# Macaron stack on 8 cores: row loads on ScalarE's queue, constants' conversion later, new turn tables

## The chip, the cores and the metric

The kernel runs on the 8 cores of one Trainium2 chip. Every core works alone on its own rows; no core waits for another. A core has TensorE (PE, matrix products), VectorE (DVE), ScalarE (ACT), GpSimd (POOL) and SyncE (SP, which here only issues DMAs). The metric is the device time in microseconds of the slowest core.

## The reference

Sixteen sequences of 256 tokens with 128 features pass through six residual stages, each behind a layer norm:

```
x = x + 0.5 * _L0_ffn_ref(_layernorm(x), ...)    # ffn0: sigmoid router, 2 of 8 experts, squared relu
x = x + _L0_attn_ref(_layernorm(x), ...)         # attn0: 16 heads, rotary part, null key, causal
x = x + 0.5 * _L0_ffn_ref(_layernorm(x), ...)    # ffn0 again
x = x + 0.5 * _L1_ffn_ref(_layernorm(x), ...)    # ffn1: softmax router, top 2 of 8, relu, biases
x = x + _L1_attn_ref(_layernorm(x), ...)         # attn1: relative position bias, causal
x = x + 0.5 * _L1_ffn_ref(_layernorm(x), ...)    # ffn1 again
```

All products are float32 in the reference.

## The kernel before

**Tiling.** Each core has two sequences, its two streams, s0 and s1. A stream's rows lie in `s.x`, 128 partitions by 2 blocks by 128 features. The two streams are independent of each other, and their stages are interleaved so that one's matrix products can run beside the other's vector work.

**Split products.** A feed-forward product is three products of rounded parts: high by high, low by high and high by low. The weights come from HBM as float32 (`ffn0_up_raw`, `ffn0_down_raw`: 8 chunks of 256 KB in turn up, down, up, down; ffn1 has 8 chunks of 512 KB). ScalarE rounds a chunk to its high part (`split_hi`, L1009), then VectorE subtracts to get the low part in two halves (`split_lo`, L1016 and L1018). For ffn1 GpSimd does the subtraction.

**A feed-forward stage** of a stream: VectorE takes the row statistics and subtracts the mean (L141, L145, L152); TensorE transposes (L173, into the PSUM tile `s_banks`); ScalarE copies the transposed rows to `s_xT` (L180); TensorE multiplies by the gate (L271), ScalarE takes the exponential (L319), VectorE ranks the experts (L425 to L447, ending in `s_wparts`). TensorE transposes these weights (L279), ScalarE copies them (`s_wT`, L326), TensorE spreads them over the partitions (L242, `spread_weights`) and ScalarE copies that (`s_wb`, L309). For each of 8 or 16 steps j, TensorE's `up(j)` makes six products (L232 to L234), VectorE scales them (L384 or L389), ScalarE makes the rounded and the full hidden rows (L338, L343), VectorE or GpSimd subtracts (L399 or L402, L361), and TensorE's `down(j)` makes six products (L256, L257, L262). `up(0)` stands ahead of the transposition of the expert weights on TensorE, and it waits for the low part of the first weight chunk.

**An attention stage:** projection (L534), ScalarE's copy to `s_qkv` (L629), rotary work on GpSimd and VectorE (L717, L785, L788), staging of q and k (L639 to L644, L503), transposes (L545), first scores (L555, L556), row maxima on VectorE (L758), which are placed beside q in two halves (L772 to L776) and transposed (L565) and copied (`s_q2T`, L653), then second scores (L583, L584), the exponential (L672), and the product with the values (L527).

**What sets the order.** Each engine has one in-order program. Every helper above is a generator that yields between its steps, and a table of digits for each engine (`TURNS`) says whose next step is written out: 0 and 1 are the streams, 2 and above the engine's other parts (on VectorE 2 is `prepare`, which makes the tables of relative positions and scales weights, 3 is `split_lo`; on ScalarE 2 and 3 are `split_hi` of ffn0 and of ffn1; on GpSimd 2 is `split_lo` of ffn1; on TensorE 2 is `prepare`). The tables move whole steps, and the waits go with them.

**The start.** SyncE issues all loads: rows of s0 (L1036), the constants in one tile `first` (L1037: the identity, the gate, the expert bias and others), the 8 chunks of ffn0 (L1003), the rows of s1 (L1039), then later constants, attention weights and ffn1. VectorE begins with the constants' conversion (L1105 to L1107: the gate negated, the identity and the spreading matrix `pick` rounded), and only then takes the rows of s0. TensorE waits for both before its first transpose.

Of the kernel before, what the change touches and what calls it, by code (L numbers as in the profile page):

```python
# [11 lines left out]
ALU = mybir.AluOpType  # L12
# [9 lines left out]
P = 128  # L22
D = 128
T = 256
ST = T // P
# [8 lines left out]
WR = WCOPIES * NPARTS * E  # L34
# [41 lines left out]
class Link:  # L76
# [5 lines left out]
    def __call__(self, instruction):  # L82
# [8 lines left out]
        "003300333333333031120002030003130002310002100011111111111011001011000000110001000100000010111111111111111111"  # L91
        "000000100111000000100010001001011100111011101000110011001010100010010111000101010110001010111110001011010011"
        "000111000101000000101101101011001101111111100111011111100011000100001100010010001001001011110010110110111111"
        "10111111"),
    "scalar": (
        "202022202200001200000001030030013103110110111111111113301000001313111111000000000000000000100111101111110111"
        "111101101001000010010000000001101110111101111011000110010000001000100010100011001100010011110011110101110001"
        "011111111111111011100000000000000000000010010111111111110111111111011010010000000010000000011010001100110010"
        "10101111111011111111111111"),
    "gpsimd": (  # L100
        "001000211100000212211111002002022000022121221121111012010001112000100000100101100001011111111111000001111100"
        "0100000001110011111111"),
    "tensor": (
        "000000000100200001000000000100000001010011011101011111111111111111111111101000010000000010001100110001100001"
        "101001010100011011010001110111001111011011111011011010100101000001000100000000000010000110001011111110011111"
        "111101010111100100011101100001000000001000100010000000101001110011000010011101001101010000001011111101101111"
        "111011111001001101110001111111111110000101100001000111001000101100011001010011111001011101110011111011111101"
        "101010101010010000000000000000100100000000010000010010011110101101111100111000101100111110100011111111101111"
# [112 lines left out]
def ffn_pe(nc, pe, s, g, f, n, c):  # L221
# [46 lines left out]
    yield  # L268
    pe.wait_ge(s.xT_ready, n + 1)
# [598 lines left out]
def program(nc, a, out):  # L868

    ctx = ExitStack()  # L870
    with ctx:
# [12 lines left out]
        at, view = 0, {}  # L884
# [329 lines left out]
```

## Time and profile before

| what | value |
|---|---|
| median of 3 runs | 301.65 us (301.4 to 302.17) |
| profiled execution, slowest core | 301.66 us |
| its span, first to last instruction (core 3) | 299.9 us |
| spans of the 8 cores | 296.3 to 299.9 us |
| PE busy / DVE busy / ACT busy / POOL busy | 262.2 / 219.9 / 194.6 / 145.7 us |
| HBM read | 12.36 MB |

The profiled execution lies at the median, and 1.8 us of it are outside the span. Busy times of a whole execution are means over stages with different limits, so the rows further down are read by stretch. A matmul that reads 256 columns starts 0.21 us after the one before it at 1.2 GHz and 0.12 us after it at 2.4 GHz, which the start times in the timeline show.

### The profile page before, as it was taken

The page shows a single profiled execution, that of the slowest core. Times are in us where ns is not written, and L with a number is a line of the kernel's source. Part 1 is how long each engine was busy: PE and PEld are TensorE (multiplying, and loading weights), DVE is VectorE, ACT ScalarE, POOL GpSimd, SP SyncE. Part 2 cuts the span into 40 slices and gives each one's busy share as a digit, 9 for nine tenths or more (in the row PEclk, how much of TensorE's full clock was granted, in tenths as well). Part 3 has the DMA queues.
Part 4 walks back from the last instruction along what each step waited for, and adds up shares of the span by engine and source line. Part 5 has one row for each costly group of instructions (what it writes and reads, how often), then busy time and mean ns, then how long its engine had stood idle before and what let it go on. Part 6 is the DMA issues. An engine that isn't in the chain of part 4 may idle for free.

```text
span 299.9 us, 5922 instructions; the slowest of 8 cores (296.3 to 299.9 us)
## 1 busy us (share of the span) xinstructions
PE 262.2 (87%) x1992; PEld 223.4 (75%) x1992; DVE 219.9 (73%) x776; ACT 194.6 (65%) x397; POOL 145.7 (49%) x186
## 2 busy tenths in 40 slices
PE   0489888868999879889999999968999699999995
PEld 0379778547566669789999998837566378999995
DVE  1698976588744577798789868877975549889673
ACT  1479789755575468588668667427748537669662
POOL 1015057931999615144746885343405306539752
PEclk9999999575555599999999999975555569999999
DMA  5999910000000000000699990000000000000000
GB/s 99 322 300 320 168 25 2 0 2 2 0 3 0 0 2 1 0 2 1 89 125 125 124 104 2 0 0 1 2 0 3 1 0 2 1 2 1 2 17 21
DMA packets 15711, 14.06 MB, mean 47 GB/s; under 512 B 1520, under 2 KB 13632, under 8 KB 15680
## 3 DMA queue, kind: packets, MB, share of 16 engines
q1 hardware_dynamic: 15680, 13.68, 24.9%
q8 instruction: 16, 0.26, 0.4%
q14 instruction: 15, 0.12, 0.2%
HBM read 12.36 MB, written 1.31 MB: 46 GB/s over the span
## 4 chain that ended last, share of the span: by engine, by line
PE 69%; DVE 13%; ACT 8%; issue 3%; POOL 3%; DMA 2%; SPq 0%; DVEq 0%; POOLq 0%; ACTq 0%
PE s_banks L527 8%; PE s_banks L232 7%; PE s_banks L262 6%; PE s_banks L234 6%; PE s_banks L233 6%; PE s_banks L256 6%; PE s_banks L257 6%; PE s_banks L583 4%; DMA ffn_up_raw<-in_up 2%; PE s_banks L534 2%; PE s_banks L242 2%; PE s_banks L555 2%; PE s_banks L556 2%; DVE s_junk L758 2%; PE s_banks L271 2%
## 5 line engine op out<-in xcount | busy, mean ns | idle before, releaser
L361 POOL TENSOR_TENSOR s_h_lo<-s_h,s_h_hi 128x512 fp32r<-128x512 f32 x56 | 75.9, 1369 | 81.2 <-ACT s_h L343 75.6
L338 ACT ACTIVATE s_h_hi<-s_scaled 128x512 fp32r<-128x512 f32 x96 | 60.0, 631 | 16.7 <-DVE s_scaled L389 9.1
L389 DVE SCALAR_TENSOR_TENSOR s_scaled<-s_banks,b,s_wb 128x256 f32<-128x256 f32 x128 | 54.6, 477 | 12.2 <-PE s_banks L234 9.3
L232 PE MATMUL s_banks<-s_x_hi,ffn_up_hi 128*128 128x256 f32 x192 | 58.1, 303 | 2.3 <-DVE s_scaled L384 1.1
L233 PE MATMUL s_banks<-s_x_lo,ffn_up_hi 128*128 128x256 f32 x192 | 55.2, 287 | 0.0
L234 PE MATMUL s_banks<-s_x_hi,ffn_up_lo 128*128 128x256 f32 x192 | 55.2, 287 | 0.0
L256 PE MATMUL s_banks<-s_h_hi,ffn_down_hi 128*128 128x256 f32 x192 | 50.2, 284 | 0.0
L257 PE MATMUL s_banks<-s_h_hi,ffn_down_lo 128*128 128x256 f32 x192 | 49.6, 281 | 0.0
L343 ACT ACTIVATE s_h<-s_scaled 128x512 f32<-128x512 f32 x76 | 47.2, 623 | 0.0
L232 PEld LDWEIGHTS s_banks<-s_x_hi,ffn_up_hi 128*128 128x128 f32 x192 | 37.7, 196 | 5.3 <-DVE s_scaled L384 3.0
L262 PE MATMUL s_banks<-s_h_lo,ffn_down_hi 128*128 128x256 f32 x192 | 38.7, 284 | 0.3 <-DVE s_h_lo L399 0.3
L233 PEld LDWEIGHTS s_banks<-s_x_lo,ffn_up_hi 128*128 128x128 f32 x192 | 37.9, 197 | 0.1
L234 PEld LDWEIGHTS s_banks<-s_x_hi,ffn_up_lo 128*128 128x128 f32 x192 | 37.6, 196 | 0.0
L257 PEld LDWEIGHTS s_banks<-s_h_hi,ffn_down_lo 128*128 128x128 f32 x192 | 36.2, 189 | 0.0
L256 PEld LDWEIGHTS s_banks<-s_h_hi,ffn_down_hi 128*128 128x128 f32 x192 | 36.2, 188 | 0.0
L262 PEld LDWEIGHTS s_banks<-s_h_lo,ffn_down_hi 128*128 128x128 f32 x192 | 29.2, 188 | 1.0 <-DVE s_h_lo L399 0.6
L384 DVE SCALAR_TENSOR_TENSOR s_scaled<-s_banks,s_wb 128x512 f32<-128x512 f32 x32 | 21.6, 684 | 5.6 <-PE s_banks L234 4.6
L527 PE MATMUL s_banks<-s_probs,s_v 128*32 128x256 f32 (+1 forms) x256 | 23.9, 528 | 0.1
L758 DVE CUSTOM_DVE_ANT_0 s_junk<-s_banks,mask 128x128 bf16<-128x128 f32 x64 | 18.6, 353 | 6.0 <-PE s_banks L556 6.0
L583 PE MATMUL s_banks<-s_q2T,s_kT 26*128 26x256 f32 x64 | 19.9, 560 | 3.2 <-ACT s_oT L614 2.7
L309 ACT COPY s_wb<-s_banks 128x512 f32<-128x512 f32 x32 | 18.6, 582 | 5.2 <-PE s_banks L242 5.0
L402 DVE SCALAR_TENSOR_TENSOR s_h_lo<-s_scaled,s_h_hi 128x512 fp32r<-128x512 f32 x20 | 18.7, 939 | 1.8 <-ACT s_h_hi L338 1.7
(159 smaller groups left out, 512.2 us busy)
## 6 DMA issues: line engine op xcount, KB each, us to landing
ffn_up_raw<-in_up SPq DMA_DIRECT2D x4, 512.0 KB, 8.9
ffn_down_raw<-in_down SPq DMA_DIRECT2D x4, 512.0 KB, 10.4
table_k<-curves_dram SPq DMA_DIRECT2D x16, 128.0 KB, 7.8
table_q<-curves_dram SPq DMA_DIRECT2D x16, 128.0 KB, 10.5
ffn_up_raw<-in_up SPq DMA_DIRECT2D x4, 256.0 KB, 7.8
ffn_down_raw<-in_down SPq DMA_DIRECT2D x4, 256.0 KB, 8.0
curves_dram<-s_curves SPq DMA_DIRECT2D x4, 256.0 KB, 12.3
wqkv<-in_wqkv SPq DMA_DIRECT2D x2, 192.0 KB, 3.5
```

The source lines that it names most:

```text
L232: mm(u, f.up_hi[:, k, :], m.x_hi[:, :], start=True, stop=False)
L233: mm(u, f.up_hi[:, k, :], m.x_lo[:, :], start=False, stop=False)
L234: last = mm(u, f.up_lo[:, k, :], m.x_hi[:, :], start=False, stop=True)
L256: mm(y, f.down_hi[:, k, :], h, start=k == 0, stop=False)
L257: mm(y, f.down_lo[:, k, :], h, start=False, stop=False)
L262: q = mm(y, f.down_hi[:, k, :], h, start=False, stop=last and i == 1 and f.b2 is None)
L338: nc.scalar.activation(m.h_hi[:, j % NH, :], m.scaled[:, j % NS, :], rounded).then_inc(s.hi_full, 1)
L343: nc.scalar.activation(m.h[:, j % NH, :], m.scaled[:, j % NS, :], rounded).then_inc(s.h_full, 1)
L361: nc.gpsimd.tensor_tensor(m.h_lo[:, j % NH, :], m.h[:, j % NH, :], m.h_hi[:, j % NH, :].bitcast(fp32), ALU.subtract).then_inc(s.lo_pool, 1)
L389: i = v.scalar_tensor_tensor(out=m.scaled[:, j % NS, k * T:(k + 1) * T], in0=s.ps[:, j % NU, k * T:(k + 1) * T], scalar=f.b1[:, 2 * j + k: ...
L527: i = mm(o, w.v[:, t, h, :], w.probs[:, h // 2 % NPR, h % 2, lo:hi], start=t == 0, stop=t == 1)
L583: mm(o[:, 0:T], w.kT[rows, j, 0:P], w.q2T[rows, j, 0:T], start=True, stop=True)
```

## The change

Four edits go together. ScalarE's queue issues the loads of both streams' rows, ahead of its table load; SyncE's begins with `first` and goes on with the weights. The constants' conversion becomes a part of its own (digit 4 of VectorE's table) that stands behind s0's first norm. TensorE no longer waits for that conversion (`const_ready`) at its start but only ahead of s0's first gate product. The turn tables of all four engines are written anew.

```diff
 TURNS = {
     "vector": (
-        "003300333333333031120002030003130002310002100011111111111011001011000000110001000100000010111111111111111111"
+        "004003333333330333303121000200021000331000201001111111111011010011100010010001100000000001101111111111111111"
...
     "scalar": (
-        "202022202200001200000001030030013103110110111111111113301000001313111111000000000000000000100111101111110111"
+        "002222020220200000100000130300031011131101111111011131010000013133111111000000000000000000100111011111110111"
...
@@ ffn_pe @@
     yield from norm_pe(nc, pe, s, g, n)
     yield
+    if n == 0:
+        pe.wait_ge(g.const_ready, 1)
     pe.wait_ge(s.xT_ready, n + 1)
...
@@ sync @@
-            rows = a["x"].rearrange("(s t p) d -> s p t d", p=P, t=ST)
-            sp.dma_start(streams[0].x[:, :, :], rows[0]).then_inc(streams[0].loaded, 16)
             sp.dma_start(first[:, :], a["first"]).then_inc(load_const, 16)
             load_chunks(sp, f0)
-            sp.dma_start(streams[1].x[:, :, :], rows[1]).then_inc(streams[1].loaded, 16)
...
@@ vector @@
-            dve.wait_ge(load_const, 16)
-            v.tensor_scalar(f0.gate, f0.gate, -1.0, None, ALU.mult)
-            v.tensor_copy(g.ident_r[:, :], g.ident[:, :])
-            v.tensor_copy(g.pick[:, :], view["pick"][0:WR, :]).then_inc(const_ready, 1)
+            def constants():
+
+                yield
+                dve.wait_ge(load_const, 16)
+                v.tensor_scalar(f0.gate, f0.gate, -1.0, None, ALU.mult)
+                v.tensor_copy(g.ident_r[:, :], g.ident[:, :])
+                v.tensor_copy(g.pick[:, :], view["pick"][0:WR, :]).then_inc(const_ready, 1)
...
-                    + [prepare(), split_lo(dve, v, f0)])
+                    + [prepare(), split_lo(dve, v, f0), constants()])
...
@@ scalar @@
+            rows = a["x"].rearrange("(s t p) d -> s p t d", p=P, t=ST)
+            for s in streams:
+                act.dma_start(s.x[:, :, :], rows[s.number]).then_inc(s.loaded, 16)
...
@@ tensor @@
             pe.wait_ge(load_const, 16)
-            pe.wait_ge(const_ready, 1)
```

**ScalarE, start of the program, before** (casts are the roundings of weight chunks):

```order
L1009 ACT_TABLE_LOAD
L1009 CAST ffn0_up_hi<-ffn0_up_raw 128x512
L180 COPY s0_xT<-s0_banks 128x256
L1009 CAST ffn0_down_hi<-ffn0_down_raw 128x512
L319 ACTIVATE s0_gexp<-s0_banks,s0_rstd 128x8 x2
L1009 CAST ffn0_up_hi<-ffn0_up_raw 128x512
L1009 CAST ffn0_down_hi<-ffn0_down_raw 128x512
L1009 CAST ffn0_up_hi<-ffn0_up_raw 128x512
L326 CAST s0_wT<-s0_banks 80x256
```

The same place in the changed kernel:

```order
L1121 DMA s0_x<-in_x 128x2x128
L1121 DMA s1_x<-in_x 128x2x128
L180 ACT_TABLE_LOAD
L180 COPY s0_xT<-s0_banks 128x256
L321 ACTIVATE s0_gexp<-s0_banks,s0_rstd 128x8 x2
L1011 CAST ffn0_up_hi<-ffn0_up_raw 128x512
L1011 CAST ffn0_down_hi<-ffn0_down_raw 128x512
L1011 CAST ffn0_up_hi<-ffn0_up_raw 128x512
L1011 CAST ffn0_down_hi<-ffn0_down_raw 128x512
L328 CAST s0_wT<-s0_banks 80x256
```

The copy of the transposed rows and the gate's exponential have moved ahead of every rounding; four roundings instead of five stand between them and the copy of the transposed expert weights.

**VectorE, start of the program, before and then in the changed kernel** (TENSOR_TENSOR into `ffn0_up_lo` is half of a chunk's low part):

```order
L1105 TENSOR_SCALAR first<-first 128x8
L1106 CAST ident_r<-first 128x128
L1107 CAST pick<-first 80x8
L141 BN_STATS s0_bn<-s0_x 128x6 x2
L145 BN_AGGR s0_mv<-s0_bn 128x2 x2
L152 TENSOR_SCALAR s0_xn<-s0_x,s0_mv 128x128 x2
L1016 TENSOR_TENSOR ffn0_up_lo<-ffn0_up_raw,ffn0_up_hi 128x256
L1018 TENSOR_TENSOR ffn0_up_lo<-ffn0_up_raw,ffn0_up_hi 128x256
L408 CAST s0_x_hi<-s0_xT 128x256
L409 TENSOR_TENSOR s0_x_lo<-s0_xT,s0_x_hi 128x256
L425 TENSOR_SCALAR s0_gsub<-s0_gexp 128x16
```

```order
L141 BN_STATS s0_bn<-s0_x 128x6 x2
L145 BN_AGGR s0_mv<-s0_bn 128x2 x2
L152 TENSOR_SCALAR s0_xn<-s0_x,s0_mv 128x128 x2
L1107 TENSOR_SCALAR first<-first 128x8
L1108 CAST ident_r<-first 128x128
L1109 CAST pick<-first 80x8
L410 CAST s0_x_hi<-s0_xT 128x256
L411 TENSOR_TENSOR s0_x_lo<-s0_xT,s0_x_hi 128x256
L427 TENSOR_SCALAR s0_gsub<-s0_gexp 128x16
L428 RECIPROCAL s0_glog<-s0_gsub 128x16
```

The norm has moved ahead of the constants, and the first low part (two halves) has moved from ahead of the split of the rows to behind the whole ranking of the experts; it now follows `s0_wparts`.

**TensorE, first attention stage, before and then in the changed kernel** (L565 and L567 transpose the q with its maxima, L583 and L585 are second scores, L555 and L557 first scores):

```order
L565 MATMUL s0_banks<-ident_r,s0_q_stage 128x128 x4
L555 MATMUL s1_banks<-s1_kT,s1_qT 128x128
L556 MATMUL s1_banks<-s1_kT,s1_qT 128x256
L555 MATMUL s1_banks<-s1_kT,s1_qT 128x128
L556 MATMUL s1_banks<-s1_kT,s1_qT 128x256
L565 MATMUL s0_banks<-ident_r,s0_q_stage 128x128 x4
L583 MATMUL s0_banks<-s0_q2T,s0_kT 128x256
```

```order
L557 MATMUL s1_banks<-s1_kT,s1_qT 128x128
L558 MATMUL s1_banks<-s1_kT,s1_qT 128x256
L567 MATMUL s0_banks<-ident_r,s0_q_stage 128x128 x8
L585 MATMUL s0_banks<-s0_q2T,s0_kT 128x256
L586 MATMUL s0_banks<-s0_q2T,s0_kT 128x128
L585 MATMUL s0_banks<-s0_q2T,s0_kT 128x256
```

The two halves of the transposes stood apart with first scores of s1 between them; now they stand together, directly ahead of the second scores.

Further down, ScalarE's copy of s0's projection for the first attention stage (L629, now L631) stands behind six hidden-row pairs of s1 where it stood behind two, and one ffn1 rounding of two that stood ahead of the staging of q and k (L639) stands behind it. TensorE's projection (L534) stands 32 products of s1 later. In the stages from the second ffn0 on, pieces change places by up to some 40 products, and no stage starts in another part of the table.

## Rows read from the trace of the kernel before

**Rows 1.** The page's granted clock, 40 equal slices of the span, in tenths

```profile
PEclk9999999575555599999999999975555569999999
```

**Rows 2.** Stretch, length; busy PE, PEld, DVE, ACT, POOL; PEclk, DMA, GB/s

```profile
17.30:22.80 5.50, 5.50 (x26) 4.74 (x25) 4.84 (x18) 4.21 (x9) 1.35 (x2) 1.00 0.94 336
...
30.00:40.00 10.00, 7.64 (x58) 6.62 (x56) 9.41 (x36) 7.17 (x14) 0.93 (x3) 1.00 0.79 144
40.00:54.00 14.00, 11.89 (x88) 10.56 (x86) 9.04 (x16) 13.43 (x27) 10.05 (x14) 0.99 0.01 1
...
282.00:296.00 14.00, 14.00 (x120) 13.97 (x118) 8.73 (x18) 8.44 (x15) 7.12 (x6) 1.00 0.04 11
```

**Rows 3.** The chain that ended last, its start: start us, us, engine, line

```profile
1.79 7.20 DMA ffn_up_raw<-in_up
...
14.01 0.25 DVE s_wparts L447
14.31 0.45 PE s_banks L279 x2
```

**Rows 4.** Timeline, start: start us, us, engine, line, operation, [idle before <-releaser]

```profile
0.81 0.42 SPq L1036 DMA_DIRECT2D s_x<-in_x  x1
0.81 1.28 ACT L1009 ACT_TABLE_LOAD   x1 [0.81 <-PEq L1206]
...
2.25 0.43 SPq L1003 DMA_DIRECT2D ffn_down_raw<-in_down  x1
...
4.67 0.17 DVE L1105 TENSOR_SCALAR first<-first 128x8 f32<-128x8 f32 x1 [4.67 <-DMA first<-in_first]
...
4.96 0.47 DVE L141 BATCH_NORM_STATS2 s_bn<-s_x 128x6 f32<-128x128 f32 x2
...
5.75 0.48 DVE L152 TENSOR_SCALAR s_xn<-s_x,s_mv 128x128 f32<-128x128 f32 x2
...
6.38 0.66 PE L173 MATMUL s_banks<-first,s_xn 128*128 128x128 f32 x2 [6.38 <-DVE s_xn L152]
...
9.53 0.37 ACT L180 COPY s_xT<-s_banks 128x256 f32<-128x256 f32 x1
...
10.00 0.42 DVE L1018 TENSOR_TENSOR ffn_up_lo<-ffn_up_raw,ffn_up_hi 128x256 fp32r<-128x256 f32 x1
```

**Rows 5.** Two DMA issues of the first 2.6 us: size, us from issue to landing

```profile
s_x<-in_x SPq DMA_DIRECT2D x1, 128.0 KB, 2.6
...
ffn_down_raw<-in_down SPq DMA_DIRECT2D x1, 256.0 KB, 7.4
```

**Rows 6.** Timeline, TensorE at the start of `up(1)` and later

```profile
17.32 0.41 PE L232 MATMUL s_banks<-s_x_hi,ffn_up_hi 128*128 128x256 f32 x1
...
17.53 0.41 PE L233 MATMUL s_banks<-s_x_lo,ffn_up_hi 128*128 128x256 f32 x1
...
23.37 0.28 PE L234 MATMUL s_banks<-s_x_hi,ffn_up_lo 128*128 128x256 f32 x1
```

**Rows 7.** Timelines of ScalarE and GpSimd ahead of the first attention stage

```profile
41.74 1.07 ACT L629 ACTIVATE s_qkv<-s_banks,s_rstd 128x384 f32<-128x384 f32 x2
```

**Rows 8.** The same, GpSimd alone

```profile
47.53 1.30 POOL L361 TENSOR_TENSOR s_h_lo<-s_h,s_h_hi 128x512 fp32r<-128x512 f32 x1 [1.26 <-ACT s_h L343]
...
50.05 0.54 POOL L717 TENSOR_TENSOR s_turned<-s_qkv,sin 128x128 f32<-128x128 f32 x1
```

**Rows 9.** Timeline of TensorE in the first attention stage

```profile
65.75 1.23 PE L545 MATMUL s_banks<-ident_r,s_k_stage 128*128 128x128 f32 x8 [0.66 <-DVE s_q_stage L503]
...
71.81 0.75 PE L565 MATMUL s_banks<-ident_r,s_q_stage 128*128 128x128 f32 x4 [0.77 <-DVE s_q_stage L776]
72.49 0.58 PE L583 MATMUL s_banks<-s_q2T,s_kT 26*128 26x256 f32 x2
```

**Rows 10.** Cores: span and mean granted clock

```profile
core 1: 297.9 us, clock 0.856
...
core 6: 296.8 us, clock 0.839
```

More of the change, by code:

```diff
@@ L95 @@
+        "100000010011100000010001000100101110011101110101100001101001000110000111101001000111000110101111001001100100"
+        "110001110001100000010101101011101110011111110011101111110001100010000110001000100101001001111010010110111101"
+        "111111111"),
     "scalar": (
-        "202022202200001200000001030030013103110110111111111113301000001313111111000000000000000000100111101111110111"
-        "111101101001000010010000000001101110111101111011000110010000001000100010100011001100010011110011110101110001"
@@ L98 @@
-        "011111111111111011100000000000000000000010010111111111110111111111011010010000000010000000011010001100110010"
-        "10101111111011111111111111"),
+        "002222020220200000100000130300031011131101111111011131010000013133111111000000000000000000100111011111110111"
+        "111101101001000010000000100001101110111011111010111000010000010000100001010011010001100101101111011100110000"
+        "111111111111110111100000000000000000000010010111111111110111111111101010000100000001000000101010001001110011"
@@ L100 @@
+        "10010111101111111111111111"),
     "gpsimd": (
-        "001000211100000212211111002002022000022121221121111012010001112000100000100101100001011111111111000001111100"
-        "0100000001110011111111"),
+        "001000212110000021221111100200002020022121211221111010100011100010000201020011100101001111111111000001111100"
+        "1000000001010111111111"),
     "tensor": (
-        "000000000100200001000000000100000001010011011101011111111111111111111111101000010000000010001100110001100001"
@@ L105 @@
[L105 to L108, printed above, removed]
+        "000000000000120000000000001001000001000101110111111111111011111111111111101000010000000010010011100001010011"
@@ L109 @@
+        "010001011000011100110001110111001111011011111011011001100100100100000001000000000100000101001011111101011111"
+        "011111010111000100101011110100000000100000100000100000100100011100010111110110000100011000001011111101111011"
+        "111110111001100001111111001111100111100100110001000101001011010001100110010101111001011101110011111011111101"
+        "101010010100100000100000000000100100000100000010010000111000100111111101001101011000100101111011111111111111"
         "11111111111111111"),
@@ L889, in program @@
                   pick=sb("pick", [WR, E], fp32r), lower=view["lower"],
-                  neg_half=view["neg_half"], eps=view["eps"], load_tables=load_tables, curve_step=curve_step, curves_stored=curves_stored)
+                  neg_half=view["neg_half"], eps=view["eps"], load_tables=load_tables, const_ready=const_ready, curve_step=curve_step, curves_stored=curves_stored)
         def split_matrices(name, blocks, stack):
```

3 lines of the change are left out of this document (removed).

## Prediction

> **What bounds the kernel now.** I read the chain that ended last first, then the timeline of its first 25 us, then busy time by stretch. The page's shares (PE 87%) hide three different limits.
>
> The start is one serial chain with no slack. The first weight chunk, issued at 1.79, lands 7.20 us later at 8.99 us [rows 3]; only then does ScalarE round it, and the copy of s0's transposed rows, queued behind that rounding, starts at 9.53 [rows 4]. Its input was there long before: the two transposes ran from 6.38 to 7.04 [rows 4]. From the copy the chain goes through gate, exponential and ranking to the expert weights, done at 14.01 + 0.25 = 14.26, then over TensorE at 14.31 [rows 3] and ScalarE to `up(1)` at 17.32 [rows 6]. From there TensorE is busy without a gap, 5.50 of 5.50 us, but at 1.2 GHz: its 256-column products start 0.21 us apart (17.32, 17.53), and only near 23 us do they take 0.28 instead of 0.41 us [rows 2, 6]. From 30 to 40 us VectorE is the fullest (9.41 of 10), from 40 to 54 ScalarE (13.43 of 14) [rows 2]. In the attention stages the granted clock falls to half (slices 8 to 14 and 25 to 32) [rows 1]. In the last feed-forward stage TensorE is full at 2.4 GHz (14.00 of 14) [rows 2]. So a lead won at the start reaches the end only if VectorE and ScalarE carry it through 17 to 54 us; past that, TensorE's work is the same in both kernels, and only waits can change.
>
> **Start, step by step.** *Rows and constants.* The rows landed at 0.81 + 2.6 = 3.4 us [rows 4, 5], and VectorE waited until 4.67 for the constants [rows 4]. Now it starts on the rows at 3.4. Statistics to centred rows took 4.96 to 5.75 + 0.48 = 6.23, that is 1.27 us [rows 4], so they end near 4.7. The constants are issued one slot of SyncE earlier; a slot is 2.25 - 1.79 = 0.46 us [rows 3, 4]. So they land near 4.2, ahead of that. The transposes then take 0.66 us, and ScalarE copies at about 5.5. ScalarE's two issues (a slot each, as SyncE's) and its table load (1.28 us [rows 4]) end near 0.81 + 0.92 + 1.28 = 3.0 us and are covered; uncovered they would cost what passes 5.5. The three conversions of constants (0.29 us from 4.67 to 4.96) move behind the centred rows and run beside the transposes: nothing, since the gate product needs them only at 5.9.
>
> *Ranking.* From the start of the copy to the finished expert weights took 14.26 - 9.53 = 4.73 us [rows 3, 4]. One rounding sat in ScalarE's queue inside that, so 4.73 is not too low. From 5.5 this gives 10.2.
>
> *Weights.* The first chunk lands at 8.99 - 0.46 = 8.5 if only its issue slot counts. The rows of s1, 128 KB, now go ahead of it; chunks of 256 KB land 0.66 us apart (8.99, then 2.25 + 7.4 = 9.65) [rows 3 to 5], so they cost up to 0.33 us more: 8.5 to 9.3 with some margin. ScalarE has rounded it by 9.3 to 9.9, before VectorE is free at 10.2. A half of the low part takes 0.42 us [rows 4], two take at most 0.84: low part at 11.0. `up(0)` therefore starts at 11.0, hardly earlier than before, but now it is what holds the weights' transposes: 6 x 0.21 = 1.3 us puts those at 12.3 to 12.4 instead of 14.31. From there to `up(1)` took 17.32 - 14.31 = 3.01 us [rows 3, 6]; roundings stand between in both kernels. `up(1)` starts at 15.4: **-1.9 us**. If sharing makes the rows of s0 land as late as the constants did (4.67), all of it comes 1.2 us later and -0.7 is left; if ScalarE's queue ahead of the `s_wb` copy gets shorter as well, -2.4.
>
> On the queues: the rows show SyncE's slot of 0.46 us and landings 0.66 us apart once weights flow. The Trainium skill ("Trainium Kernel Development and Optimization", Key Constraints) says that DMAs of SP, ACT and POOL run on the same 16 DMA engines and interleave, and that issuing from several saves only issue time. By that rule the first edit alone is worth the one slot and may be lost to s1's rows; the sum above takes no more from it.
>
> *What carries it.* VectorE takes up its long run of low halves at 10.2 instead of 14.26, with two halves more to do (0.84), so it could be 3.2 us ahead; the later chunks, 0.66 us apart, and their roundings hold it back between. TensorE, at -1.9, is then the later of the two at 17 us, but VectorE is 94% full from 30 to 40 [rows 2] and any wait it keeps comes off the lead. I take **-1.5** for what passes 40 us (ends -0.5 and -2.1).
>
> *Clock.* TensorE ran at 1.2 GHz until near 23 us, 5.5 us after it had become busy without gaps [rows 2, 6]. If the rise comes as much earlier as the work does, 1.9 us at double speed save up to 0.9; VectorE at 4.84 of 5.50 takes back about half: **-0.4** (0 to -1.7, if it rises earlier by twice that on the slow cores).
>
> **Ahead of the first attention stage.** ScalarE's copy of the projection (1.07 us for two, 0.96 of its queue) started at 41.74, but GpSimd used it only at 50.05 [rows 7, 8]. It now stands behind the sixth hidden pair of s1, for whose product GpSimd waited until 47.53 [rows 8]. ScalarE is full here (13.43 of 14) [rows 2], so that pair comes up to 0.96 us earlier, and with it GpSimd's memsets and rotary step. The copy has a cover of the product and the memsets, 50.05 - 47.53 = 2.5 us, for its own 0.96; without that cover it would cost the 0.96 again. The delayed projection (32 products x 0.12 = 3.8 us later) still ends before ScalarE comes to the copy. A GpSimd subtraction (1.28 us) now stands between s1's products, inside an idle time of 1.26 or more. I take **-0.6** (0 to -1.0).
>
> **Inside the first attention stage.** Before, half of the q transposes were done early, and second scores began at 72.49, right behind the other half's start at 71.81 [rows 9]. Now eight transposes stand together, and the first half's copy must follow: one more 0.75 us. Against it, VectorE's q low part of s1, for which TensorE waited 0.66 us at 65.75 [rows 9], now stands ahead of the placing of the maxima. +0.7 and -0.3: **+0.4** (0 to +0.8). All other turns from there on are swaps whose waits the trace of before cannot show: 0, with 1.4 us to either side, the two waits at hand there (0.66 and 0.77 us [rows 9]).
>
> **Sum:** -1.5 - 0.4 - 0.6 + 0.4 = -2.1 us on the profiled execution's 301.66, which is the median: **299.5 us**. "Same" is within 0.3%, 300.75 to 302.55, about what a measurement of this kernel can tell from no change.
>
> **Rivals.** *The lead is swallowed.* VectorE has the same work in 30 to 40 us as before; if it, not TensorE, sets the end of the first stage, and the start's gain sits in its former idle time, only the -0.5 end of the carry and half of the rest survive: -0.5 + 0 - 0.3 + 0.4 = -0.4, 301.2. For it: rows 2. Against: VectorE itself begins its long queue of low halves at 10.2 rather than 14.2.
>
> *Slower: the clock.* In the attention stages and shortly behind them TensorE runs at half speed [rows 1]. What it did before the clock fell there was to wait for VectorE and ScalarE between short products. If new waits like the grouped transposes keep it low longer, each 2 us more of low clock in full feed-forward work costs 1 us. With the lead of 2.1, the result is slower than before once the low stretches last over 4.2 us longer, and outside "same" from 6; at 7 us it is 303.0. Against it: core 6 has the lower mean clock and the shorter span (0.839, 296.8) and core 1 the reverse (0.856, 297.9) [rows 10], so 5 us of full clock more or less did not decide a span. The Trainium skill ("TensorE: Matmul & The Clock Gate", What's actually happening) has the gate set by how busy the array has been recently; the rise near 23 us and the fall in the attention stages agree.
>
> *More than forecast.* Everything at its far end, -2.4 with an early full clock and ScalarE's whole 0.96: -2.1 - 1.2 - 0.9 + 0 = -4.2, 297.5.
>
> *The edits don't do what they say:* s0's rows had landed before anything used them, so a load issued on another queue brings nothing and may land late; then the copy starts at 6.7 and the -0.7 end holds, of which -0.5 is carried: -0.5 - 0 - 0.6 + 0.4 = -0.7, 300.9.
>
> **Chances.** Forecast (298.3 to 300.7) 0.54; more 0.12; loads landing late 0.08; swallowed 0.15; slower by the clock or by waits in the new turns 0.11. Below 300.75: 0.70, with half of the late-landing case. Within: 0.19. Above 302.55: 0.11. The range leaves out about 2 in 10: 297.6 to 302.3.
>
> **What would show it.** ScalarE's first copy near 5.5 and not 9.53; expert weights near 10.2; `up(0)` held by the low part near 11.0; `up(1)` near 15.4; the 0.12 us spacing before 23; s0's rotary step 2 to 3 us earlier than 50.05; L567's eight in one row with second scores 1.4 us behind their start; low clock as long as before. I am wrong if `up(1)` leads by 1.9 us and the rotary step by less than 0.5 (swallowed), if the first copy waits for a load, or if the first stage leads and the lead shrinks in the half-clock stretches.

## The result, and the profile after

| | before | changed |
|---|---|---|
| time, 20 runs each | 301.76 us median (300.61 to 303.08) | 300.16 us median (298.70 to 303.48) |
| ratio | | 0.9957, 95% interval 0.9938 to 0.9976 |
| profiled execution | 301.66 us | 302.07 us |
| span, median of the cores / slowest | 298.5 / 299.9 us | 296.3 / 300.3 us |
| `up(1)` of s0, median (all cores) | 16.9 us (14.3 to 18.1) | 15.9 us (15.5 to 16.4) |
| end of s0's first x update, median | 36.7 us | 34.4 us |
| s0's rotary step begins, median | 48.8 us | 47.0 us |

The change is faster by 0.2 to 0.6%: 1.3 us by the ratio, 1.6 us by the two medians. In some executions of either kernel a die gets a lower clock whatever the program does; they are left out of the ratios, 303.48 us is one of them, and of e_gate_early below only cores 2 and 3 up to 39 us and of e_to24 cores 0 to 5 are read. The profiled execution is one of the changed kernel's longer ones: eight of its twenty lie at 298.7 to 299.4 us and nine above 301. The mean granted clock of the cores, which every execution reports, tells the two groups apart. In the eight short ones no core is below 0.844; in the eight above 301 us that count, one or two cores are at 0.829 or 0.830, and the slowest core is one of them each time. In the 36 executions of the kernel before that count, timed beside the experiments, no core is below 0.833. In the profiled execution it is core 4. The view of the cores (span, mean granted clock):

```profile
core 1: 295.1 us, clock 0.855
core 2: 294.4 us, clock 0.855
...
core 4: 300.3 us, clock 0.830
core 5: 298.3 us, clock 0.846
```

Six of the eight cores end at 294.4 to 297.3 us; cores 4 and 5 end at 300.3 and 298.3. Core 4 is 0.5 us behind core 3 at s1's first x update, 2.4 us ahead of the place at 127 us that the next lines show, 3.9 behind it, and 5.1 at the end. The page's clock line, and busy time by stretch, for core 4, the slowest (columns as in [rows 2]):

```profile
PEclk9999999565555699979999999955555559999999
```

```profile
17.30:22.80 5.50, 5.50 (x31) 4.80 (x30) 5.23 (x20) 4.43 (x10) 2.81 (x3) 1.00 1.03 199
30.00:40.00 10.00, 7.59 (x55) 6.47 (x54) 8.98 (x28) 9.03 (x18) 3.48 (x4) 1.00 0.85 194
40.00:54.00 14.00, 12.10 (x91) 10.83 (x90) 9.51 (x19) 11.90 (x26) 11.34 (x17) 0.94 0.02 4
...
282.00:296.00 14.00, 14.00 (x120) 14.00 (x120) 9.30 (x20) 9.16 (x17) 7.73 (x6) 1.00 0.04 11
```

Against [rows 1] there is a new dent in the clock line (the 7 in slice 18, 128 to 135 us), and the second low stretch is deeper (5555555 where it was 7555556). The deeper second stretch is not new: cores 0, 2 and 6 of the kernel before are at half clock for 50 us in one piece there too (busy time by stretch, core 0, 193 to 243.5 us: granted clock 0.50). From 17.3 to 22.8 us VectorE is busy 5.23 us instead of 4.84 [rows 2]: its low parts stand earlier.

The start in the timeline of core 4, against [rows 3, 4, 6]:

```profile
0.81 0.97 ACTq L1121 DMA_DIRECT2D s_x<-in_x  x2
0.81 0.40 SPq L1037 DMA_DIRECT2D first<-in_first  x1
1.27 0.42 SPq L1005 DMA_DIRECT2D ffn_up_raw<-in_up  x1
...
4.01 0.49 DVE L141 BATCH_NORM_STATS2 s_bn<-s_x 128x6 f32<-128x128 f32 x2 [4.01 <-DMA s_x<-in_x]
...
5.44 0.66 PE L173 MATMUL s_banks<-first,s_xn 128*128 128x128 f32 x2 [5.44 <-DVE s_xn L152]
...
6.14 0.37 ACT L180 COPY s_xT<-s_banks 128x256 f32<-128x256 f32 x1 [3.05 <-PE s_banks L173]
...
10.68 0.24 DVE L449 TENSOR_TENSOR s_wparts<-s_w,s_wparts 128x80 fp32r<-128x80 f32 x1
...
11.74 0.55 PE L232 MATMUL s_banks<-s_x_hi,ffn_up_hi 128*128 128x256 f32 x1 [4.09 <-DVE ffn_up_lo L1020]
...
13.16 0.41 PE L281 MATMUL s_banks<-ident_r,s_wparts 128*80 128x128 f32 x2
...
16.10 0.42 PE L232 MATMUL s_banks<-s_x_hi,ffn_up_hi 128*128 128x256 f32 x1
```

The first copy starts at 6.14 where it started at 9.53, the expert weights are done at 10.92 instead of 14.26, and `up(0)` (11.74) is what holds their transposes (13.16).

The attention stage on the same core, against [rows 7 to 9]:

```profile
44.96 1.02 ACT L631 ACTIVATE s_qkv<-s_banks,s_rstd 128x384 f32<-128x384 f32 x2
```

```profile
45.13 1.30 POOL L363 TENSOR_TENSOR s_h_lo<-s_h,s_h_hi 128x512 fp32r<-128x512 f32 x1 [1.78 <-ACT s_h L345]
...
47.64 0.58 POOL L719 TENSOR_TENSOR s_turned<-s_qkv,sin 128x128 f32<-128x128 f32 x1
```

```profile
63.15 1.25 PE L547 MATMUL s_banks<-ident_r,s_k_stage 128*128 128x128 f32 x8
...
67.25 0.75 PE L567 MATMUL s_banks<-ident_r,s_q_stage 128*128 128x128 f32 x4
69.23 0.75 PE L567 MATMUL s_banks<-ident_r,s_q_stage 128*128 128x128 f32 x4 [1.23 <-DVE s_q_stage L778]
69.91 0.58 PE L585 MATMUL s_banks<-s_q2T,s_kT 26*128 26x256 f32 x2
```

The copy now follows the sixth pair and the rotary step comes 2.4 us earlier. The eight q transposes, neighbours in TensorE's order, still run as two fours 1.98 us apart, since the second half waits for VectorE.

### The profile page after: what moved, and what is told of

It is laid out like the page before. It is cut to its first block, busy times and chain, and to the rows that moved or that the text cites. A ratio compares the mean times of both kernels' runs of the same rounds, so it can differ in the third digit from the quotient of the medians.

```text
span 300.3 us, 5924 instructions; the slowest of 8 cores (294.4 to 300.3 us)
## 1 busy us (share of the span) xinstructions
PE 264.7 (88%) x1992; PEld 227.2 (76%) x1992; DVE 216.5 (72%) x776; ACT 195.5 (65%) x397; POOL 146.5 (49%) x186
## 4 chain that ended last, share of the span: by engine, by line
PE 66%; DVE 16%; POOL 6%; ACT 5%; issue 4%; DMA 1%; DVEq 0%; POOLq 0%; ACTq 0%
PE s_banks L529 7%; PE s_banks L232 7%; PE s_banks L234 6%; PE s_banks L233 6%; PE s_banks L262 6%; PE s_banks L256 6%; PE s_banks L257 5%; PE s_banks L585 4%; PE s_banks L536 2%; DVE s_junk L760 2%; PE s_banks L242 2%; PE s_banks L547 2%; POOL s_h_lo L363 2%; PE s_banks L557 2%; PE s_banks L558 2%
## 5 line engine op out<-in xcount | busy, mean ns | idle before, releaser
L391 DVE SCALAR_TENSOR_TENSOR s_scaled<-s_banks,b,s_wb 128x256 f32<-128x256 f32 x128 | 54.1, 476 | 12.1 <-PE s_banks L234 11.3
L256 PE MATMUL s_banks<-s_h_hi,ffn_down_hi 128*128 128x256 f32 x192 | 51.0, 289 | 0.0
L345 ACT ACTIVATE s_h<-s_scaled 128x512 f32<-128x512 f32 x76 | 47.2, 621 | 0.0
L256 PEld LDWEIGHTS s_banks<-s_h_hi,ffn_down_hi 128*128 128x128 f32 x192 | 36.4, 190 | 0.4
L257 PEld LDWEIGHTS s_banks<-s_h_hi,ffn_down_lo 128*128 128x128 f32 x192 | 36.5, 190 | 0.1
L311 ACT COPY s_wb<-s_banks 128x512 f32<-128x512 f32 x32 | 18.6, 581 | 8.1 <-PE s_banks L242 7.7
L585 PE MATMUL s_banks<-s_q2T,s_kT 26*128 26x256 f32 x64 | 20.5, 564 | 3.0 <-ACT s_oT L616 2.7
L760 DVE CUSTOM_DVE_ANT_0 s_junk<-s_banks,mask 128x128 bf16<-128x128 f32 x64 | 18.6, 354 | 4.4 <-PE s_banks L558 4.4
L674 ACT ACTIVATE s_probs<-s_biased_scores 128x384 f32<-128x384 f32 x32 | 15.9, 521 | 6.4 <-DVE s_biased_scores L834 4.0
```

Of the source, the lines that this page charges most:

```text
L256: mm(y, f.down_hi[:, k, :], h, start=k == 0, stop=False)
L257: mm(y, f.down_lo[:, k, :], h, start=False, stop=False)
L345: nc.scalar.activation(m.h[:, j % NH, :], m.scaled[:, j % NS, :], rounded).then_inc(s.h_full, 1)
L391: i = v.scalar_tensor_tensor(out=m.scaled[:, j % NS, k * T:(k + 1) * T], in0=s.ps[:, j % NU, k * T:(k + 1) * T], scalar=f.b1[:, 2 * j + k: ...
L585: mm(o[:, 0:T], w.kT[rows, j, 0:P], w.q2T[rows, j, 0:T], start=True, stop=True)
```

## The experiments

"Median core" is the median of the eight cores of the profiled execution. The table gives, for each kernel, when `up(1)` starts, when the first x updates of s0 and of s1 end (all three medians), the spans, and on how many cores the clock falls to half between 30 and 45 us and between 106 and 190 us. Ratios are to the kernel before, timed alongside.

| kernel | `up(1)` | s0's x | s1's x | span: median, slowest | half clock 30-45 / 106-190 | ratio (95%) |
|---|---|---|---|---|---|---|
| before | 16.9 | 36.7 | 52.7 | 298.5, 299.9 | 0 / 0 | |
| changed | 15.9 | 34.4 | 51.1 | 296.3, 300.3 | 1 / 2 | 0.9957 (0.9938-0.9976) |
| e_head | 16.1 | 36.4 | 52.9 | 298.0, 300.4 | 4 / 0 | 0.9986 (0.9959-1.0013) |
| e_early | 16.0 | 34.6 | 52.0 | 296.3, 297.2 | 3 / 0 | 0.9954 (0.9924-0.9985) |
| e_late | 16.2 | 36.1 | 52.1 | 298.0, 302.2 | 1 / 3 | 1.0087 (1.0046-1.0128) |
| e_sp_rows | 15.8 | 34.5 | 52.5 | 296.1, 297.5 | 6 / 1 | 0.9935 (0.9903-0.9968) |
| e_to35 | 16.1 | 34.8 | 54.0 | 299.0, 302.1 | 7 / 0 | |
| e_stage3_undo | 16.0 | 34.7 | 51.4 | 297.0, 299.0 | 1 / 2 | 0.9967 (0.9941-0.9994) |
| e_weights_first | 15.1 | 33.6 | 51.4 | 295.3, 296.8 | 6 / 0 | 0.9929 (0.9894-0.9964) |
| e_lows_late | 16.0 | 36.6 | 53.3 | 297.7, 301.0 | 0 / 1 | |
| e_fill | 15.2 | 33.9 | 50.8 | 295.4, 298.2 | 2 / 2 | 0.9937 (0.9907-0.9966) |
| e_fill_early | 14.9 | 33.5 | 50.2 | 294.9, 296.9 | 1 / 1 | 0.9905 (0.9865-0.9945) |

**Which part of the change pays.** Two kernels splice the tables: one keeps the changed code and order up to some 10 us, one up to the end of the first stage (the line shown is TensorE's first; the other tables are cut at the same places).

```diff
 e_head
-        "000000000000120000000000001001000001000101110111111111111011
+        "000000000100200001000000000100000001010011011101011111111111
 e_early
         "000000000000120000000000001001000001000101110111111111111011
...
-        "010001011000011100110001110111001111011011111011011001100100
+        "101001010100011011010001110111001111011011111011011010100101
```

> The changed kernel with its new turns only up to the first scaling of s0 (VectorE 18 digits, ScalarE 12, GpSimd 1, TensorE 9), and the turns of before from there on; loads and constants as changed. If the start alone gives the gain, about 1.6 us below before, the end of s0's first stage (s_x on VectorE) 1.5 to 2.5 us earlier on the slow cores. If the rest of the new turns gives it, within 0.5 us of before, although up(1) starts near 15.9.

> The changed kernel with its new turns up to the end of the first feed-forward stage of both streams and the turns of before from there on. If all of the gain is made in the first stage, it equals the changed kernel, about 300.2, ratio 0.995. If the turns of the later stages matter, it differs from the changed kernel by more than 0.7 us in either direction; if they lengthen the low-clock stretches, it is faster than the changed kernel, 299.2.

Measured: with the head alone `up(1)` leads by 0.8 us, s0's x update by 0.3, and the time is not told from the kernel before (the second case of e_head). With the order of the whole first stage, all of the gain is there (0.9954 against 0.9957, the first case of e_early), not the 299.2 us of its last case. No core of its profiled execution shows half clock between the attention stages, but two of its six executions have a core at 0.829, so the long executions don't need the later order.

The complement, and the queue alone:

```diff
 e_late (the kernel before, changed from the first attention stage on; TensorE's second line)
-        "101001010100011011010001110111001111011011111011011010100101
+        "010001011000011100110001110111001111011011111011011001100100
```

> The kernel of before (loads, constants, turns) up to the end of the first feed-forward stage of both streams, with the new turns from there on. If the later turns are neutral, 301.8 as before. If they help by their own, 300.5 to 301; if they cost by grouped transposes and lost clock, 302.5.

```diff
 e_sp_rows
+            rows = a["x"].rearrange("(s t p) d -> s p t d", p=P, t=ST)
+            sp.dma_start(streams[0].x[:, :, :], rows[0]).then_inc(streams[0].loaded, 16)
             sp.dma_start(first[:, :], a["first"]).then_inc(load_const, 16)
             load_chunks(sp, f0)
+            sp.dma_start(streams[1].x[:, :, :], rows[1]).then_inc(streams[1].loaded, 16)
...
-            rows = a["x"].rearrange("(s t p) d -> s p t d", p=P, t=ST)
-            for s in streams:
-                act.dma_start(s.x[:, :, :], rows[s.number]).then_inc(s.loaded, 16)
```

> The changed kernel with the rows' loads back on SyncE's queue at their old places, all else as changed. The Trainium skill's rule that queues share the DMA engines and save only issue time: within 0.3 us of the changed kernel, the first statistics of s0 near 3.5 to 4 us either way. If the second queue matters, later by 0.5 us or more; if s1's rows ahead of the weights cost, earlier by 0.3 us.

The later order alone makes the kernel 0.5 to 1.3% slower (median 304.5 us, past the 302.5 of the worst case): cores 1, 4 and 6 show half clock from 111.2 to 112.5 us on, right behind a wait of TensorE of 1.9 us (timeline, core 1), and they are the three slowest (300.9 to 302.2 us); on the other five that wait is 1.25 to 1.27 us and no half clock follows. The three are also the ones whose first low stretch lasts longest, to 108 or 109 us against 101 to 105, so that the wait by itself brings the half clock is not shown.

```profile
110.69 0.44 PE L173 MATMUL s_banks<-first,s_xn 128*128 128x128 f32 x2 [1.93 <-DVE s_xn L152]
```

Loading the rows by ScalarE's queue is worth nothing: back on SyncE's the ratio is 0.9935, whose interval overlaps the changed kernel's, and `up(1)` starts at the same time (15.82 against 15.85 us). The rows themselves land later by ScalarE's queue: the first statistics start at 3.4 to 4.3 us (median 3.8), and with SyncE's queue at 2.9 to 3.4 (median 3.2). The lead is lost on cores 0, 6 and 7, where TensorE's first transpose waits for the constants, and on 2 and 3, where VectorE waits for the first rounded chunk.

**Where in the first stage.** At s0's x update the head alone leads by 0.3 us and the whole order by 2.3, so 2 us come from the order between 10 us and that update. On core 2 the kernel before, and then the changed one, VectorE's two last low parts of the up chunks in the timeline:

```profile
23.01 0.40 DVE L1016 TENSOR_TENSOR ffn_up_lo<-ffn_up_raw,ffn_up_hi 128x256 fp32r<-128x256 f32 x1
25.32 0.59 DVE L1018 TENSOR_TENSOR ffn_up_lo<-ffn_up_raw,ffn_up_hi 128x256 fp32r<-128x256 f32 x1
```

```profile
16.55 0.42 DVE L1018 TENSOR_TENSOR ffn_up_lo<-ffn_up_raw,ffn_up_hi 128x256 fp32r<-128x256 f32 x1
17.61 0.41 DVE L1020 TENSOR_TENSOR ffn_up_lo<-ffn_up_raw,ffn_up_hi 128x256 fp32r<-128x256 f32 x1
```

In the kernel before TensorE waits 0.65 us for the last of them (timeline, core 2), and later for the expert weights of s1; in the changed kernel only the latter of the two is left, 2.05 us earlier (the second line shown is the wait that follows it, for s0's centred rows, to which e_fill comes back):

```profile
26.06 0.36 PE L232 MATMUL s_banks<-s_x_hi,ffn_up_hi 128*128 128x256 f32 x1 [0.65 <-DVE ffn_up_lo L1018]
32.63 0.32 PE L279 MATMUL s_banks<-ident_r,s_wparts 128*80 128x128 f32 x2 [0.91 <-DVE s_wparts L447]
```

```profile
30.58 0.32 PE L281 MATMUL s_banks<-ident_r,s_wparts 128*80 128x128 f32 x2 [0.78 <-DVE s_wparts L449]
35.95 0.41 PE L173 MATMUL s_banks<-first,s_xn 128*128 128x128 f32 x2 [1.39 <-DVE s_xn L152]
```

Four kernels test it: changed order up to 24 us, up to 35 us, and the changed kernel with one piece of one engine's table taken back.

```diff
 e_lows_late, VectorE's first line
-        "004003333333330333303121000200021000331000201001111111
+        "004003333333330333112000203000313000231000201001111111
 e_gate_early, TensorE's first line
-        "000000000000120000000000001001000001000101110111111111
+        "000000000000120001000000000100000001010011010111111111
 e_to24 and e_to35, TensorE's first line
-        "000000000000120000000000001001000001000101110111111111
+        "000000000000120001000000000100000001010011011101011111
+        "000000000000120000000000001001000001000101111101011111
```

> The changed kernel's code and its turns up to about 24 us (TensorE's first 17 turns, VectorE's 31, ScalarE's 22, GpSimd's 6), the kernel before's turns from there. With the head alone (some 10 us) the first x update of s0 lay at the kernel before's time, with the turns to the end of the first feed-forward stage it lay 2 us earlier on the median core. Theory A, the gain comes from VectorE's and ScalarE's order while the weights arrive (15 to 24 us): s0's first x update near 34.6 us. Theory B, it comes from the turns behind that, the second half of the first stage: near 36.4 us, as with the head alone.

> The same with the changed turns up to about 35 us (TensorE's first 44 turns, VectorE's 59, ScalarE's 41, GpSimd's 8), which takes in the move of the projection's copy no more. Theory A and B alike: s0's first x update near 34.6 us; s0's rotary step near 47.2 us if what stands behind 35 us (ScalarE's projection copy behind the sixth pair of s1) carries nothing, near 47.8 if it carries the 0.6 us that the prediction gave it.

> The changed kernel with one piece of VectorE's table (its turns 19 to 37, some 11 to 26 us) as in the kernel before, so that the last low parts of the ffn0 weights stand behind several scaled rows again (near 23 and 25 us instead of 16 to 18). Everything else is the changed kernel's. In the kernel before TensorE waited 0.50 to 0.93 us near 26 us for a low part (L1018), in the changed kernel not at all. Theory A, VectorE's earlier low parts are one leg of the gain in the first stage and TensorE's later gate product of s1 the other: the wait near 26 us is back, and s0's first x update comes at 35 to 36.5 us instead of 34.4 on the median core. Theory B, VectorE is full there in either order and only TensorE's order counts: s0's first x update stays within 0.3 us of 34.4.

> The changed kernel with one piece of TensorE's table (its turns 18 to 44, some 18 to 33 us) as in the kernel before, so that s1's first gate product (L273) stands ahead of the fourth of s0's hidden-row steps again instead of behind the sixth, where it waits for ScalarE's copy of the transposed rows (L180). VectorE keeps its early low parts. Theory A, this is the second leg of the gain: TensorE waits 0.5 to 0.9 us for that copy near 23 us, and s0's first x update comes at 35.0 to 36.5 us on the median core instead of 34.4. Theory B, VectorE's early low parts carry all of it: s0's first x update within 0.3 us of 34.4.

TensorE's and VectorE's timelines on core 2, of e_to24, e_lows_late and e_gate_early: what TensorE waits for, and s0's x update.

```profile
23.75 0.58 PE L273 MATMUL s_banks<-first,s_xT 128*128 128x8 f32 x4 [0.89 <-ACT s_xT L180]
...
36.45 0.42 DVE L459 SCALAR_TENSOR_TENSOR s_x<-s_banks,s_x 128x256 f32<-128x256 f32 x1
```

```profile
26.11 0.36 PE L232 MATMUL s_banks<-s_x_hi,ffn_up_hi 128*128 128x256 f32 x1 [1.24 <-DVE ffn_up_lo L1020]
...
35.90 0.41 DVE L459 SCALAR_TENSOR_TENSOR s_x<-s_banks,s_x 128x256 f32<-128x256 f32 x1
```

```profile
23.47 0.58 PE L273 MATMUL s_banks<-first,s_xT 128*128 128x8 f32 x4 [1.13 <-ACT s_xT L180]
...
36.84 0.42 DVE L459 SCALAR_TENSOR_TENSOR s_x<-s_banks,s_x 128x256 f32<-128x256 f32 x1 [1.38 <-PE s_banks L299]
```

In the changed kernel that update starts at 33.60 on core 2, in the kernel before at 36.31. So there are two legs, and neither carries anything alone: with the low parts late TensorE waits for them (theory A of e_lows_late, which expected 35 to 36.5; the update ends at 36.6, median), with s1's gate product early it waits for ScalarE's copy of s1's rows (e_to24, near its theory B, 36.9, median of cores 0 to 5; e_gate_early, 37.3 on both cores read, past the 35.0 to 36.5 of its theory A and later than in the kernel before, 36.7). The waits shown, 1.24 and 1.13 us on core 2, are about half of what each kernel loses (2.3 and 3.2 us), and each piece taken back holds some other turns too. That both pieces are needed is shown; that the low parts and the gate product are the whole of it is not.

e_to35 has s0's update at 34.8, as expected, and gives 3 us back in s1: without the changed place of the projection TensorE stands still for it (timeline, core 3), with s1's products queued behind.

```profile
39.32 1.56 PE L536 MATMUL s_banks<-wqkv,s_xT 128*128 128x384 f32 x4 [1.98 <-ACT s_xT L180]
```

Its rotary step came at 50.1 us on the median core, against 47.2 and 47.8 expected: the move behind 35 us is worth more than either theory gave it, once s0 is early. Part of it is half clock, which seven of the eight cores show there; on core 3, which does not, the rotary step comes at 48.7 and s1's update at 52.7, 1.6 us behind the changed kernel's 51.1.

**The half clock behind the first stage.** The changed kernel's core 4 at the start of s0's first ffn1 stage, by stretch; then the same place in the program on core 3 of the same execution, which kept the full clock, 2.43 us earlier, as s0's x update ahead of it is; then that place on core 3 of the kernel before:

```profile
124.00:127.00 3.00, 1.93 (x13) 1.32 (x12) 2.43 (x8) 1.71 (x5) 1.93 (x3) 1.00 0.00 0
127.00:131.00 4.00, 4.00 (x22) 4.00 (x23) 2.99 (x11) 2.72 (x7) 1.88 (x2) 0.57 0.00 0
```

```profile
121.57:124.57 3.00, 1.93 (x13) 1.32 (x12) 2.42 (x8) 1.71 (x5) 1.93 (x3) 1.00 0.00 0
124.57:128.57 4.00, 4.00 (x35) 4.00 (x36) 3.90 (x14) 3.90 (x9) 1.91 (x2) 1.00 0.00 0
```

```profile
126.36:129.36 3.00, 1.93 (x13) 1.31 (x12) 2.42 (x8) 1.69 (x4) 1.93 (x3) 1.00 0.03 5
```

TensorE is busy 1.93 of 3.00 us in all three, and none of the eight cores of the kernel before falls there. So what TensorE did in those 3 us, the same in both kernels, does not tell the cores apart that fall. Core 4 then starts 22 matmuls in 4 us, core 3 35. From s0's to s1's x update of the second ffn0 cores 4 and 5 take 20.1 and 20.0 us, the others 18.5 or 18.6: 1.5 us each. The suspect was TensorE's one wait of 1.26 us ahead of s1's transposes at 108 us, which in the kernel before is two (0.34 and 0.76 us):

```diff
 e_stage3_undo, one piece each of TensorE's (shown), ScalarE's and GpSimd's table
-        "...1111011011111011011001100100100100000001000000000100000101001011
+        "...1111011011111011011010100101000001000100000000000010000110001011
```

> The changed kernel with the turns of TensorE, ScalarE and GpSimd in the second ffn0 stage taken from the kernel before, so that s1's transposes of that stage (L173) stand four s0 turns earlier again. In the changed kernel TensorE waits 1.26 us in one piece there, in the kernel before 0.34 and 0.76 in two, and two of eight cores then show 3.4 us at half clock near 126 us. Theory A, the one long wait brings the extra half clock: no core shows half clock between 104 and 190 us, the slowest core ends 2 to 3 us earlier, near 297.5 of span, 298.5 to 299 in time. Theory B, these turns have nothing to do with it: some cores still show it, and the time is that of the changed kernel, 300.2 within 0.7.

Theory A fell: two cores still fall to half clock near 126 us, and the time is that of the changed kernel within 0.7 us (300.6, median of 12). But none of its twelve executions has a core below 0.839, where ten of the changed kernel's nineteen have one at 0.828 to 0.830, and none is below 299.9 us either. So the order of this stage does bear on how the times spread; by which stretches is not shown.

**The head, and a wait with products put in.** One kernel puts the expert weights' transposes ahead of `up(0)` in s0's first stage, one moves s0's transposes for the attention behind two s1 steps besides, one also goes back to the order of before from the first attention stage on.

```diff
 e_weights_first
+    early = n == 0 and s.number == 0
+    if early:
+        weights()
+        yield
     pe.wait_ge(s.xsplit_ready, c + 1)
     up(0)
     yield
-    pe.wait_ge(s.w_ready, c + 1)
...
+    if not early:
+        weights()
+        yield
 e_fill, besides, TensorE's first line
-        "000000000000120000000000001001000001000101110111111111
+        "000000000000120000000000001001000001000101111101111111
 e_fill_early, besides, as e_early
```

> The changed kernel with, in s0's first stage, the transposes of the expert weights (L281) ahead of the first step's products on TensorE. In the changed kernel the weights are done at 10.92 us on the slowest core, the transposes follow at 13.16 behind up(0), which waited for the low part until 11.74. Theory A, the head of TensorE's queue sets up(1): ScalarE's copy comes behind the fourth rounding at about 12.4, up(1) starts near 15.0 instead of 16.1, and 0.5 to 1 us of it reaches the end. Theory B, the weight chunks and their low parts set it: up(1) near 15.8, and the time within 0.3% of the changed kernel's.

> The kernel with the expert weights' transposes first, and with s0's transposes (L173) of the first attention stage behind two more first products of s1 on TensorE. There TensorE waited 1.38 to 1.40 us in one piece for the centred rows (33.6 to 35.0 us), and on 6 of 8 cores a stretch of 3.4 us at half clock began between 33 and 37 us; those cores ended s1's stage 1.3 to 1.8 us after the other two. Theory A, the one long wait is what brings the half clock there: with the products in it, fewer than three cores show half clock between 30 and 40 us, s1's x update comes near 50 us on the median core instead of 51.5, and spans are 0.5 to 1.5 us shorter than 295.3 (median). Theory B, the half clock comes whatever fills that wait: 5 cores or more show it still, and spans are within 0.4 us.

> The same, with the turns of the kernel before from the first attention stage on. With those turns no core showed half clock between 104 and 190 us, with the changed ones 1 or 2 of 8 did. Theory A, the changed kernel's later turns cost what they save: median time 297.5 to 299 us, ratio to the kernel before 0.985 to 0.992, no half clock in the second ffn0 and fewer slow executions than with the changed turns. Theory B, the later turns are worth the 0.6 us seen between the eighth and ninth x update: 0.5 us slower than the other.

The transposes wait only for the weights now, and `up(1)` starts 0.8 us earlier in the median, as theory A of e_weights_first had it (timeline of e_weights_first, core 4, against the changed kernel's 13.16 and 16.10):

```profile
11.11 0.43 PE L279 MATMUL s_banks<-ident_r,s_wparts 128*80 128x128 f32 x2 [3.34 <-DVE s_wparts L457]
11.87 0.55 PE L232 MATMUL s_banks<-s_x_hi,ffn_up_hi 128*128 128x256 f32 x1 [0.33 <-DVE ffn_up_lo L1028]
...
15.19 0.42 PE L232 MATMUL s_banks<-s_x_hi,ffn_up_hi 128*128 128x256 f32 x1
```

The lead arrives at s0's x update (33.6), but on six of eight cores a stretch of half clock is seen between 32 and 40 us, and s1's update is no earlier (51.4). At the end the ratio, 0.9929, is not told from the changed kernel's 0.9957. Busy time by stretch of core 1, which has it, of core 2, which hasn't, at the same place in the program (0.59 us earlier), and of e_fill's core 2:

```profile
32.00:35.90 3.90, 2.25 (x16) 1.63 (x15) 3.73 (x15) 3.05 (x6) 0.74 (x2) 1.00 0.98 301
35.90:39.30 3.40, 3.40 (x19) 3.40 (x18) 1.71 (x4) 3.08 (x7) 3.40 (x4) 0.50 0.76 93
```

```profile
31.41:35.31 3.90, 2.23 (x16) 1.61 (x15) 3.73 (x15) 3.04 (x6) 0.73 (x2) 1.00 0.93 247
35.31:38.71 3.40, 3.40 (x31) 3.36 (x30) 2.18 (x5) 3.40 (x8) 3.40 (x4) 1.00 0.77 95
```

```profile
32.00:35.90 3.90, 3.38 (x21) 2.42 (x20) 3.69 (x16) 2.93 (x7) 0.33 (x2) 1.00 0.94 243
```

Core 2 was as little busy (2.23 us) as core 1 (2.25) and kept the full clock. With the two steps put into the wait (3.38 us busy) two cores fall, both at 33 us, ahead of where the wait was, and s1's update comes at 50.8: the count is that of theory A of e_fill, of whose gain the end shows none (median span 295.4 against 295.3). That filling the wait is what did it is not shown. The changed kernel has the same wait unfilled, 1.37 to 1.41 us on all eight cores, and one of them falls. Over the changed kernel, e_early, e_sp_rows, e_stage3_undo, e_weights_first and e_lows_late, all with the wait, 1, 3, 6, 1, 6 and 0 of eight cores are at half clock there, 17 of 48; over e_fill and e_fill_early, without it, 3 of 16. Single executions differ as much without any change there.

e_fill_early is the fastest of all: 299.24 us median of 7 runs (298.77 to 300.01), ratio 0.9905. That is within the ratio of its theory A, though its time lies just above the 297.5 to 299 and one core still falls at 125 us. Its point estimate beats the changed kernel's, but the intervals (0.9865 to 0.9945, and 0.9938 to 0.9976) overlap: it is faster than the kernel before, and likely, not surely, faster than the changed one.

## Why the prediction was right, and where it was not

The forecast was 299.5 us, ratio 0.993; measured is 0.9957, 1.3 us instead of 2.1, inside the range, and the time lies below 300.75 us (0.70). Several steps missed and partly cancel, so that the number came near is in part luck.

- **Rows and constants.** The intervals held: copy to expert weights 10.92 - 6.14 = 4.78 us (4.73), transposes to `up(1)` 2.94 (3.01). All of it lies 0.6 to 0.7 us late, since VectorE got the rows at 4.01, not 3.4: the forecast took SyncE's landing time for ScalarE's queue, where rows land 0.6 us later in the median (e_sp_rows). On the median core `up(1)` leads by 1.0 us instead of 1.9. The size is off for a second reason: the forecast compared with the slowest core of before, whose `up(1)` is late (17.3; its cores range from 14.3 to 18.1), and the changed kernel's are nearly alike (15.5 to 16.4). The copy held until 9.53 behind the first rounding is a matter of the odd cores alone: there it starts at 9.0 to 10.3, on the four even ones, where the first rounding starts by 6.9 us, at 5.9 to 7.9.
- **The first edit** is worth nothing, as the sum had it (e_sp_rows). The Trainium skill ("Trainium Kernel Development and Optimization", Key Constraints) has several issuing queues save only issue time; e_sp_rows agrees, with 0.9935 against 0.9957.
- **What carries it, -1.5:** this step failed. The lead of the head is swallowed, as the first rival had it (e_head: 0.8 us at `up(1)`, 0.3 at the x update). In its place two pieces of the order between 10 and 34 us, of which the low parts and s1's gate product are the ones that waits point at, give 2 us. The forecast costed the low parts as carrying a lead, not as a wait taken away, and did not name the gate product. That 1.5 is near the 1.6 us by which s1's x update leads in the median is luck.
- **Clock rise, -0.4:** the 0.12 us spacing is there from 20.2 us instead of 21.0 on the median core (18.2 to 21.9, before 18.7 to 23.0), worth up to 0.4 us by the doubled speed. [Rows 2] put a granted clock of 1.00 on 17.3 to 22.8 us, while products start 0.21 us apart until near 23 us; at the start the level is to be read from the start times.
- **Projection copy, -0.6:** the marks held (rotary step 2.4 us earlier), the value did not. From s0's x update to the rotary step it takes 12.6 us now, 12.1 before (medians), and s1's update comes 16.7 after s0's, not 16.0. So this stretch got 0.5 to 0.7 us longer where the forecast had 0.6 saved. The step was needed so that the other turns keep their gain (e_to35), and the forecast had it as a gain of its own.
- **Inside the attention stage, +0.4:** L547 to the second scores takes 69.91 - 63.15 = 6.76 us, before 72.49 - 65.75 = 6.74 [rows 9]. Adjacent in the order was not adjacent in time; second scores start 2.66 us behind the first L567, not 1.4.
- **Low clock as long as before:** wrong on two of eight cores, at 1.5 us each for 3.4 us of half clock. It is not the mechanism of the "slower" rival, which was new waits: TensorE's waits at that place are those of the kernel before (1.93 of 3.00 us busy in both). The Trainium skill ("TensorE: Matmul & The Clock Gate", What's actually happening) ties the gate to how busy the array has just been. The pieces did come behind partly busy stretches, but cores with the same 1.93 us kept the full clock, so this does not tell the cores apart. Half clock near 126 us was seen on 8 of 56 cores with the changed order behind the first stage (changed, e_late, e_sp_rows, e_stage3_undo, e_weights_first, e_lows_late, e_fill), and on 1 of 46 with the order of before (before, e_head, e_early, e_to24, e_to35, e_fill_early). That points at the later order, and no run names the turn. The median span leads by 2.2 us and the time by 1.3; the executions that have a core at 0.829 or 0.830 are the long ones, and which stretches of them bring it was seen in one execution alone.

## What to carry to other kernels

A lead at the head is worth only what the engine that is full next can pass on; look there for waits, and expect that an early wait hides a second one a few us later, so that two moves pay only together. Where a sum rests on one core, read the same mark on all cores first. When cores differ in their clock, compare them at the same place in the program, not at the same microsecond, and count over several executions before a wait is blamed: here six of eight cores fell in one kernel and one of eight in another around the same 1.4 us wait.

## What was not expected of the hardware

Half clock for 3.4 us came on some cores at a place where other cores, in the same execution and with the same program, kept the full clock (22 against 35 matmuls in 4 us), after the same busy time of TensorE (1.93 of 3.00 us). Such a piece is 1.5 us of the 5.1 by which core 4 ends behind core 3. A change that puts the median core 2.2 us ahead can so leave the slowest core of one execution where it was (300.3 against 299.9 us of span).
